# The seam between heads and experts: when the resident weights are signalled, and the reciprocals of the softmax denominators on 128 partitions

## The chip, the cores and the metric

One core of one Trainium2 chip runs the whole program. The metric is the device time of one execution in microseconds (us). The kernel is written engine by engine: TensorE (PE) does matmuls and transposes, VectorE (DVE), ScalarE (ACT) and GpSimd (POOL) work element by element, SyncE (SP) issues most transfers. Engines meet only at semaphores: one engine adds to a semaphore, another waits until it has reached a number.

## The reference

```
xn = layernorm(x)                                   # x: [2, 1024, 512]
# attention: 16 heads of 32, causal, with a linear bias per head
q, k, v = split(xn @ qkv_w.T + qkv_b)
s = softmax(mask(q @ k.T / sqrt(32) + slope * rel)) @ v
s = s @ out_w.T + out_b
# experts: 32 of them, the best 8 of each token, weights renormalised
probs = softmax(xn @ router_w.T); rw, sel = top_k(probs, 8); rw /= sum(rw)
g = silu(sum_e w_e * ((silu(xn @ w_gate[e]) * (xn @ w_up[e])) @ w_down[e]))
out = x + s * g
```

## The kernel before

Every float32 factor of a large product is split into two float16 parts (a first and a second half of its digits), and a product is three float16 matmuls (`three`, L660). The program has four stages.

1. Up to about 200 us: layer norm, the transposes, the projections, the router, and the list of which token goes to which expert.
2. Heads, to 557 us: 32 turns (16 heads times 2 sequences). PE, ACT and DVE compute scores, the exponentials and the values. Beside them DVE, ACT and POOL split the experts' weights, one expert in each turn: ACT makes the first half of the gate and up weights, DVE the second (`split_lo`, L1372, which adds to `w16_lo`), POOL both halves of the down weights (`split_down`, which adds to `wd16_lo`). For 29 experts the halves are stored to DRAM (`w_tab`). The last three splits are those of experts 0, 1 and 2. Their halves are written straight into the three resident slots (`wslot`) from which the expert stage reads and are never stored. The sums of each turn, 32 rows of values and one row of denominators, go to `o_dram` (`store_head`, L484).
3. Experts, from 557 us to 1208 us: 160 blocks of 128 tokens. POOL gathers the tokens of a block from `x_tab` (L1647; up to seven blocks ahead in its program, but the gather of block b waits for the transposes of block b-4), PE transposes them (`turn_block`, L846), ACT copies them (`take_block`, L1080), PE multiplies with the gate and up weights (`gate_up`, 12 matmuls of L660), ACT and DVE make the hidden values (L1085, L1426, L1429, L1090, L1091, L1434, L1435), PE transposes them (`turn_hidden`, L865) and multiplies with the down weights (`down`, 3 matmuls of L660, then L878, L879), DVE scales the result (`weigh`, L1448), and POOL adds it into `y_sum` by an indirect DMA (L1656). POOL's order is gather of block b+7, store of block b; a store waits for the one two blocks before.
4. Output, to the end: the denominators' reciprocals, the experts' sums, the output projection, and the product with the input.

`gate_up` waits for `w_ld`, `down` for `wd_ld`: 16 for each loaded expert. The three resident experts are not loaded, so SP adds 48 to both by hand (L571, L572). The denominators come back from `o_dram` into `rden` (L563), DVE inverts them between the first four blocks and its loop over the others (L1469), and SP stores them (L590) and reads them back, spread over features (L599), for stage 4. SP's order at the seam is written out by hand and runs from top to bottom; an entry that waits holds up all behind it. The sixteen loads into `o_T` (L565, 256 KB each) bring the heads' sums back for stage 4.

Of the kernel before, what the change touches and what calls it, by code (L numbers as in the profile page):

```python
# [21 lines left out]
def attention_times_moe_kernel(nc, x, qkv_w, qkv_b, out_w, out_b, slopes, router_w, w_gate, w_up, w_down, out):  # L22
    B, S, D = x.shape
    H = slopes.shape[0]
    HD = D // H
    E, _, I = w_gate.shape
    P = 128
    T = B * S
    NT = T // P
    C = D // P  # L30
# [16 lines left out]
    WSLOTS = 3  # L47
# [15 lines left out]
    o_dram = nc.dram_tensor("o_sums", [H, HD + 1, T], F32, kind="Internal").ap()  # L63
    rden_dram = nc.dram_tensor("o_rdens", [H, T], F32, kind="Internal").ap()
# [8 lines left out]
    with ExitStack() as ctx:  # L73
# [3 lines left out]
        def sem(name):  # L77
            return ctx.enter_context(nc.semaphore(name))
# [22 lines left out]
        v_flat = v_sb[:, :, :, :].rearrange("p t h d -> p (t h d)")  # L101
# [156 lines left out]

        rb = [v_flat[:, i * D:(i + 1) * D].rearrange("p (c k) -> p c k", c=C) for i in range(4)]
        xr = [v_flat[:, i * D:(i + 1) * D] for i in range(4, 8)]  # L260
        rden = v_flat[0:H, 8 * D:8 * D + T]

        at = 0
        ya = []
# [58 lines left out]
        den_ld = sem("den_ld")  # L323
        rden_ok = sem("rden_ok")
        rden_st = sem("rden_st")
# [22 lines left out]
        w_ld = sem("w_ld")  # L348
        wd_ld = sem("wd_ld")
# [48 lines left out]
        def _(sp):  # L398
# [80 lines left out]
            def store_head(h, b):  # L479
                tok = slice(b * S, (b + 1) * S)  # L480
                sp.wait_ge(o_out, h * 2 + (b + 2))
                o_ = o_dram[bass.ds(h, 1), :, tok].rearrange("h d (i two q) -> (h d) i two q", two=2, q=P)
                for odd in range(2):
                    sp.dma_start(o_[:, :, odd, :], o_sb[b].rearrange("d (i q) -> d i q", q=P)[VW * odd:VW * odd + HD + 1, :, :])\  # L484
                        .then_inc(o_st[b], 16)
# [32 lines left out]
            def four_heads(g, this_expert, first, tail):  # L518

                for l, (hh, b) in enumerate(PAIR):  # L520
                    n, i = g * NL + l, l % 2
                    if not (first and l == 0):
                        sp.wait_ge(w16_lo, n)
                        sp.sem_inc(sp_seen, 1)
                        if not (tail and l > 1):
                            store_gate_up(this_expert + l - 1, 1 - i)
                        if not (tail and l == NL - 1):
                            load_gate_up(this_expert + l + 1 - (E if tail else 0), 1 - i)
                        store_head(g * 2 + (l + 1) // 2 - 1, 1 - b)
                    sp.wait_ge(wd16_lo, n + 1)  # L530
                    if not (tail and l > 0):
                        store_down(this_expert + l, i)
                    if not (tail and l > 1):
                        load_down(this_expert + l + 2 - (E if tail or last_loop and l == NL - 1 else 0), i)
                    if not tail:
                        sp.wait_ge(st_full, n * QT + QT)
                        load_head(g + 1, l)
# [18 lines left out]
            sp.dma_start(slot_tab[:, :, :], slots.rearrange("(p b) j -> p b j", p=P)).then_inc(list_ld, 16)  # L556
            four_heads(H // 2 - 1, (H // 2 - 1) * NL + WSLOTS, False, True)
            sp.wait_ge(w16_lo, HEADS)
            store_head(H - 1, 1)
            for b in range(B):  # L560
                sp.wait_ge(o_st[b], 32 * H + 32)

            sp.dma_start(rden, o_dram[:, HD, :]).then_inc(den_ld, 16)  # L563
            for h in range(H):
                sp.dma_start(o_T[h * HD % P:h * HD % P + HD, h * HD // P, :], o_dram[h, 0:HD, :]).then_inc(ot_ld, 16)  # L565

# [1 line left out]
            for i in range(2):  # L568
                sp.wait_ge(w_st[i], (E - WSLOTS + 1 - i) // 2 * 16)
                sp.wait_ge(wd_st[i], (E - WSLOTS + 1 - i) // 2 * 16)  # L570
            sp.sem_inc(w_ld, 16 * WSLOTS)  # L571
            sp.sem_inc(wd_ld, 16 * WSLOTS)  # L572

            def load_slot(g, s):
                e = g * WSLOTS + s
# [11 lines left out]
                load_slot(E // WSLOTS, s)  # L587

            sp.wait_ge(rden_ok, 1)
            sp.dma_start(rden_dram, rden).then_inc(rden_st, 16)  # L590
            sp.wait_ge(rden_st, 16)

            def load_early(g, q):

# [531 lines left out]
        def _(dve):  # L1126
# [324 lines left out]
            def four_blocks(g, first=False, tail=False):  # L1451
                for q in range(4):
                    b, s = g * 4 + q, q % 2
                    if not (tail and q >= 2):
                        hidden(b + 2, s)
                    if not (tail and q == 3):
                        take_hidden(b + 1, 1 - s)
                    if not (tail and q >= 2):
                        hidden_lo(b + 2, s)
                    weigh(g, q, first)  # L1460
# [4 lines left out]
            hidden_lo(1, 1)  # L1465
            take_hidden(0, 0)
            four_blocks(0, first=True)
            dve.wait_ge(den_ld, 16)
            dve.reciprocal(rden, rden).then_inc(rden_ok, 1)  # L1469
            with dve.Fori(0, NB // 4 - 2) as g:  # L1470
                four_blocks(g + 1)
# [226 lines left out]
```

## Time and profile before

| | |
|---|---|
| time, median of 3 runs | 1302.13 us (1301.21 to 1303.62) |
| the profiled execution: its time, its span | 1304.36 us, 1302.2 us |
| PE busy, DVE, ACT, POOL | 1171.8 us (90%), 838.7 (64%), 696.2 (53%), 786.3 (60%) |
| mean granted clock of TensorE | 0.972 of full speed |
| chain that ended last | PE 59%, DVE 16%, issue 11%, SP's queue 5%, DMA 4% |
| DMA | 275.87 MB, mean 212 GB/s; hardware queue q1 45.4%, software queue q0 33.7% of 16 engines |

The span runs from the first to the last instruction. Busy shares are means over four stages with different limits, so they say little about one place. A row of the chain of waits gives a start, a duration and what was being waited for or done there. The queue q1 carries the transfers that SP issues, q0 the indirect ones of POOL.

### The profile page before, as it was taken

The page shows a single profiled execution, that of the slowest core. Times are in us where ns is not written, and L with a number is a line of the kernel's source. Part 1 is how long each engine was busy: PE and PEld are TensorE (multiplying, and loading weights), DVE is VectorE, ACT ScalarE, POOL GpSimd, SP SyncE. Part 2 cuts the span into 40 slices and gives each one's busy share as a digit, 9 for nine tenths or more (in the row PEclk, how much of TensorE's full clock was granted, in tenths as well). Part 3 has the DMA queues.
Part 4 walks back from the last instruction along what each step waited for, and adds up shares of the span by engine and source line. Part 5 has one row for each costly group of instructions (what it writes and reads, how often), then busy time and mean ns, then how long its engine had stood idle before and what let it go on. Part 6 is the DMA issues. An engine that isn't in the chain of part 4 may idle for free.

```text
span 1302.2 us, 31888 instructions
## 1 busy us (share of the span) xinstructions
PE 1171.8 (90%) x8902; PEld 645.1 (50%) x8903; DVE 838.7 (64%) x2104; ACT 696.2 (53%) x1240; POOL 786.3 (60%) x672
## 2 busy tenths in 40 slices
PE   4898999999999999957999999999999999999465
PEld 3454334454445445434565555555555556555122
DVE  5527848888888888727555555555555555455588
ACT  3654208888888888933444444444444444444121
POOL 5643746777888776433666666666666666665100
PEclk9998999999999999978999999999999999999788
DMA  8339306898889989785899999989989898876686
GB/s 309 137 131 302 122 1 223 277 285 271 265 280 279 281 279 284 214 203 132 196 214 225 225 215 219 215 182 213 226 204 217 217 216 206 163 138 105 147 253 204
DMA packets 138312, 275.87 MB, mean 212 GB/s; under 512 B 20992, under 2 KB 54912, under 8 KB 137728
## 3 DMA queue, kind: packets, MB, share of 16 engines
q1 hardware_dynamic: 98336, 191.35, 45.4%
q0 software_dynamic: 39936, 84.05, 33.7%
q8 instruction: 17, 0.28, 0.1%
q14 instruction: 23, 0.19, 0.0%
HBM read 164.74 MB, written 110.40 MB: 211 GB/s over the span
## 4 chain that ended last, share of the span: by engine, by line
PE 59%; DVE 16%; issue 11%; SPq 5%; DMA 4%; ACT 2%; DVEq 1%; POOL 1%; ACTq 0%; POOLq 0%
PE bank L660 39%; PE bank L846 6%; DVE scratch L1345 5%; PE bank L731 4%; DVE xT_all L1372 3%; PE bank L878 3%; PE bank L879 3%; PE bank L865 2%; SPq L599 1%; DMA scratch<-y_sum 1%; PE bank L773 1%; DVE mn L1345 1%; DVE v_sb L1469 1%; DMA x_parts<-scratch 1%; ACT scratch L1027 1%
## 5 line engine op out<-in xcount | busy, mean ns | idle before, releaser
L660 PE MATMUL bank<-xT_all,scratch 128*128 x2400 | 474.2, 340 | 12.0 <-SPq L571 10.1
L1656 POOL DMA_INDIRECT y_sum<-scratch,row_idx x160 | 254.0, 1587 | 176.9 <-DVE scratch L1448 88.2
L660 PEld LDWEIGHTS bank<-xT_all,scratch 128*128 128x128 f16 x2400 | 224.5, 98 | 143.3 <-issue 21.7
L1426 DVE SCALAR_TENSOR_TENSOR scratch<-scratch,bank 128x192 f32<-128x192 f32 x160 | 56.6, 354 | 246.8 <-ACT scratch L1085 246.7
L1345 DVE CUSTOM_DVE_ANT_0 scratch<-bank,scratch 128x1024 f32<-128x1024 f32 (+7 forms) x256 | 190.7, 754 | 37.1 <-PE bank L731 31.2
L1027 ACT ACTIVATE scratch<-bank,k_bias 128x1024 f32<-128x1024 f32 (+7 forms) x256 | 185.4, 738 | 48.2 <-PE bank L773 19.8
L1647 POOL DMA_INDIRECT scratch<-x_parts,tok_idx x160 | 161.6, 1010 | 63.5 <-issue 32.5
L1080 ACT ACTIVATE scratch<-bank 128x1024 f16<-128x1024 f16 x160 | 163.8, 1024 | 48.9 <-PE bank L846 44.9
L773 PE MATMUL bank<-scratch 128*64 128x128 f32 (+3 forms) x960 | 177.4, 426 | 5.7 <-ACT scratch L1027 3.2
L1607 POOL DMA_INDIRECT slot_list<-o_all x128 | 135.5, 1059 | 35.0 <-issue 34.9
L1085 ACT ACTIVATE scratch<-bank 128x192 f32<-128x192 f32 x160 | 52.9, 331 | 159.7 <-PE bank L660 159.7
L1090 ACT ACTIVATE scratch<-scratch 128x128 f16<-128x128 f32 x160 | 49.5, 310 | 147.5 <-DVE scratch L1429 147.5
L1448 DVE TENSOR_SCALAR scratch<-bank,slot_w 128x512 f32<-128x512 f32 x160 | 118.9, 743 | 2.4 <-PE bank L879 1.5
L846 PEld LDWEIGHTS bank<-identh,scratch 128*128 128x128 f16 x1280 | 79.1, 98 | 64.9 <-issue 42.8
L846 PE MATMUL bank<-identh,scratch 128*128 128x128 f16 x1280 | 98.6, 220 | 9.3 <-DMA scratch<-x_parts,tok_idx 3.8
L660 PE MATMUL bank<-xT_all,wT 128*128 128x512 f16 x384 | 92.3, 396 | 1.6 <-issue 0.8
L1627 POOL TENSOR_TENSOR xT_all<-wT,xT_all 128x512 f16<-128x512 f32 x64 | 89.4, 1418 | 0.0
L660 PE MATMUL bank<-wT,scratch 128*128 128x512 f16 x192 | 54.4, 445 | 38.4 <-DVE scratch L1490 38.4
L1624 POOL CAST xT_all<-wT 128x512 f16<-128x512 f32 x64 | 38.9, 635 | 78.5 <-ACT wT L1022 78.5
L773 PEld LDWEIGHTS bank<-scratch 128*64 128x64 f32 x960 | 63.7, 136 | 34.4 <-ACT scratch L1027 17.9
L1434 DVE TENSOR_TENSOR scratch<-scratch 128x128 f16<-128x128 f32 x160 | 46.8, 293 | 47.5 <-ACT scratch L1091 47.4
L1372 DVE SCALAR_TENSOR_TENSOR xT_all<-wT,xT_all 128x768 f16<-128x768 f32 x64 | 74.4, 1166 | 4.0 <-ACT xT_all L1015 4.0
(166 smaller groups left out, 1729.7 us busy)
## 6 DMA issues: line engine op xcount, KB each, us to landing
w_parts<-xT_all SPq DMA_DIRECT2D x29, 768.0 KB
xT_all<-w_parts SPq DMA_DIRECT2D x29, 768.0 KB, 5.7
w_parts<-xT_all SPq DMA_DIRECT2D x29, 512.0 KB, 5.6
xT_all<-w_parts SPq DMA_DIRECT2D x29, 512.0 KB, 7.4
wT<-in_L_ffn_w_gate_dram SPq DMA_DIRECT2D x32, 384.0 KB, 4.9
wT<-in_L_ffn_w_up_dram SPq DMA_DIRECT2D x32, 384.0 KB, 5.6
y_sum<-scratch SPq DMA_DIRECT2D x4, 2176.0 KB, 8.8
qk_parts<-scratch SPq DMA_DIRECT2D x64, 128.0 KB, 1.8
```

The costliest lines, as they stand in the source:

```text
L660: ins = pe.matmul(o, aT(i), b(j), start=first and k == 0, stop=last and k == 2, **kw)
L773: ins = pe.matmul(bank[VW * odd:VW * (odd + 1), 6 + l % 2, i // 2 * P:512], v_cur[l % 2][:, j, :], p_[:, i - j:QT - j:2, :], start=(j == 0 ...
L846: ins = pe.transpose(t[:, c, :], xg[q][:, c * P:(c + 1) * P], identh[:, :])
L1027: act.activation(pr[j % 2][:, 0:S - j * P], bank[:, 2 + 2 * (j % 2):4 + 2 * (j % 2), :].rearrange("p a k -> p (a k)")[:, 0:S - j * P], ACT ...
L1080: act.activation(xb[s].rearrange("p c q -> p (c q)"), bank[:, s, :].bitcast(F16), ACT.Copy).then_inc(xb_ok, 1)
L1345: dve.tensor_tensor_reduce(tb[:, at_:at_ + keys], s_[:, 0:keys], alibi[hh][:, S - keys:S], -1.0 / SS, 3.0e38, ALU.add, ALU.min, mn[:, i:i ...
L1372: ins = dve.scalar_tensor_tensor(out=to, in0=raw, scalar=SW, in1=h, op0=ALU.mult, op1=ALU.subtract)
L1448: dve.tensor_scalar(ysb[q], bank[:, 4 + q % 2, :], slot_w[:, bass.ds(g * 4 + q, 1)], None, ALU.mult)\
L1607: pool.indirect_dma_start(slots, bass.IndirectOffsetOnAxis(ap=place[:, c:c + 1].bitcast(U32), axis=0), payload[:, c, :], None).then_inc(li ...
L1627: ins = pool.tensor_tensor(slot_d[to][:, k, 1, :], raw, slot_d[to][:, k, 0, :], ALU.subtract)
L1647: pool.indirect_dma_start(xg[q], None, x_tab, bass.IndirectOffsetOnAxis(ap=tok_idx[:, b:b + 1].bitcast(U32), axis=0))\
L1656: pool.indirect_dma_start(y_sum[b % 2], bass.IndirectOffsetOnAxis(ap=row_idx[:, b:b + 1].bitcast(U32), axis=0), ysb[b % 4], None, compute_ ...
```

## The change

Two edits, in three places. First, SP adds 48 to `w_ld` and `wd_ld` right after it has seen the last `w16_lo` (the `wd16_lo` of that turn it has waited for just before), ahead of the last head's store; before, this stood behind the store, its wait, the load of the denominators, the sixteen loads into `o_T`, and the waits for the stores to `w_tab`. Second, the 16 x 2048 denominators lie on 128 partitions as 128 x 256: partition a*16 + h holds head h's tokens a*256 to a*256 + 255. They are loaded and stored by eight DMAs instead of one each, and the reciprocal goes over 256 columns instead of 2048. The tile moves to another free part of `v_sb`.

```diff
-        rden = v_flat[0:H, 8 * D:8 * D + T]
+        NR = H * T // P
+        rden = v_flat[:, T * C:T * C + NR]
...
             sp.wait_ge(w16_lo, HEADS)
+            sp.sem_inc(w_ld, 16 * WSLOTS)
+            sp.sem_inc(wd_ld, 16 * WSLOTS)
             store_head(H - 1, 1)
             for b in range(B):
                 sp.wait_ge(o_st[b], 32 * H + 32)
-            sp.dma_start(rden, o_dram[:, HD, :]).then_inc(den_ld, 16)
+            for a in range(P // H):
+                sp.dma_start(rden[a * H:(a + 1) * H, :], o_dram[:, HD, a * NR:(a + 1) * NR]).then_inc(den_ld, 16)
...
-            sp.sem_inc(w_ld, 16 * WSLOTS)
-            sp.sem_inc(wd_ld, 16 * WSLOTS)
...
             sp.wait_ge(rden_ok, 1)
-            sp.dma_start(rden_dram, rden).then_inc(rden_st, 16)
-            sp.wait_ge(rden_st, 16)
+            for a in range(P // H):
+                sp.dma_start(rden_dram[:, a * NR:(a + 1) * NR], rden[a * H:(a + 1) * H, :]).then_inc(rden_st, 16)
+            sp.wait_ge(rden_st, 16 * (P // H))
...
-            dve.wait_ge(den_ld, 16)
+            dve.wait_ge(den_ld, 16 * (P // H))
             dve.reciprocal(rden, rden).then_inc(rden_ok, 1)
```

SP's program at the seam, before (`v_sb<-o_sums` is the load of the denominators, `o_all<-o_sums` those into `o_T`; additions to a semaphore have no row of their own here, and the 48 are added behind the waits of L583's row):

```order
L484 DMA o_sums<-scratch 33x4x128 [waits o_out,w16_lo,wd16_lo]
L484 DMA o_sums<-scratch 33x4x128
L563 DMA v_sb<-o_sums 16x2048 [waits o_st1,o_st0]
L565 DMA o_all<-o_sums 32x2048 x16
L583 UNCONDITIONAL_BRANCH [waits w_st1,wd_st1,wd_st0,o_out,w_st0]
```

The same place in the changed kernel, whose lines are numbered a little higher:

```order
L486 DMA o_sums<-scratch 33x4x128 [waits wd16_lo,w16_lo,o_out]
L486 DMA o_sums<-scratch 33x4x128
L568 DMA v_sb<-o_sums 16x256 [waits o_st1,o_st0]
L568 DMA v_sb<-o_sums 16x256 x7
L570 DMA o_all<-o_sums 32x2048 x16
L586 UNCONDITIONAL_BRANCH [waits w_st1,wd_st0,wd_st1,w_st0,o_out]
```

The 48 are now added ahead of the first of these rows, between its wait for `w16_lo` and its wait for `o_out`; seven more loads stand ahead of the sixteen. On DVE, at the end of the first four blocks, before:

```order
L1435 TENSOR_TENSOR scratch<-scratch 128x64
L1448 TENSOR_SCALAR scratch<-bank,slot_w 128x512 [waits y_full]
L1469 RECIPROCAL v_sb<-v_sb 16x2048 [waits den_ld]
L1470 UNCONDITIONAL_BRANCH
L1470 ISA
L1426 SCALAR_TENSOR_TENSOR scratch<-scratch,bank 128x192 [waits tanh_ok]
```

And in the changed kernel:

```order
L1439 TENSOR_TENSOR scratch<-scratch 128x64
L1452 TENSOR_SCALAR scratch<-bank,slot_w 128x512 [waits y_full]
L1473 RECIPROCAL v_sb<-v_sb 128x256 [waits den_ld]
L1474 UNCONDITIONAL_BRANCH
L1474 ISA
L1430 SCALAR_TENSOR_TENSOR scratch<-scratch,bank 128x192 [waits tanh_ok]
```

Nothing moves on DVE; only the shape of one instruction differs. PE, ACT and POOL keep every instruction and its place.

## Rows read from the trace of the kernel before

**Rows 1.** Window 700 to 800: us, PE, PEld, DVE, ACT, POOL, PEclk, DMA share, GB/s.

```profile
700.00:800.00 100.00, 98.71 (x721) 58.34 (x721) 54.01 (x156) 46.88 (x104) 67.12 (x52) 1.00 0.91 217
```

**Rows 2.** The chain that ended last, at the seam: start us, us, what.

```profile
556.78 0.70 DVE scratch L1379
...
557.89 3.33 DMA o_sums<-scratch
...
561.67 0.42 SPq L565
...
569.31 0.42 SPq L565
```

**Rows 3.** Timeline of PE at the seam: start, duration, work, [idle before <-releaser].

```profile
559.44 0.62 PE L846 MATMUL bank<-identh,scratch 128*128 128x128 f16 x8 [0.92 <-DMA scratch<-x_parts,tok_idx]
570.13 3.97 PE L660 MATMUL bank<-xT_all,scratch 128*128 x12 [10.07 <-SPq L571]
...
574.39 2.11 PE L660 MATMUL bank<-xT_all,scratch 128*128 x12
```

**Rows 4.** Timelines of ACT and POOL at the seam and the first blocks.

```profile
558.60 1.02 ACT L1080 ACTIVATE scratch<-bank 128x1024 f16<-128x1024 f16 x1 [2.47 <-issue]
...
557.07 0.96 POOL L1647 DMA_INDIRECT scratch<-x_parts,tok_idx  x1 [0.30 <-issue]
...
578.23 1.07 POOL L1647 DMA_INDIRECT scratch<-x_parts,tok_idx  x1 [2.45 <-PE bank L846]
583.08 1.64 POOL L1656 DMA_INDIRECT y_sum<-scratch,row_idx  x1 [3.79 <-DVE scratch L1448]
```

**Rows 5.** Windows of half a microsecond, for the granted clock; columns as in rows 1.

```profile
560.00:560.50 0.50, 0.06 (x2) 0.00 (x0) 0.00 (x0) 0.41 (x1) 0.50 (x1) 0.77 0.99 281
...
614.50:615.00 0.50, 0.50 (x3) 0.24 (x2) 0.00 (x0) 0.00 (x0) 0.50 (x1) 0.61 0.79 131
```

**Rows 6.** Timeline of DVE around the reciprocal.

```profile
593.86 0.27 DVE L1435 TENSOR_TENSOR scratch<-scratch 128x64 f16<-128x64 f32 x1
594.06 0.74 DVE L1448 TENSOR_SCALAR scratch<-bank,slot_w 128x512 f32<-128x512 f32 x1
594.72 12.93 DVE L1469 RECIPROCAL v_sb<-v_sb 16x2048 f32<-16x2048 f32 x1
```

**Rows 7.** Timeline of PE around the reciprocal; L865 comes once in each block.

```profile
593.07 0.61 PE L846 MATMUL bank<-identh,scratch 128*128 128x128 f16 x8
...
595.47 0.33 PE L865 MATMUL bank<-identh,scratch 128*128 128x128 f16 x3
...
609.34 0.50 PE L865 MATMUL bank<-identh,scratch 128*128 128x128 f16 x3 [9.37 <-DVE scratch L1435]
...
615.72 0.33 PE L865 MATMUL bank<-identh,scratch 128*128 128x128 f16 x3
...
623.01 0.33 PE L865 MATMUL bank<-identh,scratch 128*128 128x128 f16 x3
...
631.17 0.33 PE L865 MATMUL bank<-identh,scratch 128*128 128x128 f16 x3
```

**Rows 8.** Us from issue to landing of L565 (16), the gathers and the stores (160 each).

```profile
DMA to landing us min/median/max: 5.8/10.6/17.9
...
DMA to landing us min/median/max: 3.8/5.8/10.6
...
DMA to landing us min/median/max: 2.7/5.5/10.2
```

**Rows 9.** DMA queues (packets, MB, share) in 581:582 us, then q0 in 700:800 us.

```profile
q1 hardware_dynamic: 19, 0.12, 55.0%
q0 software_dynamic: 19, 0.08, 32.7%
...
q0 software_dynamic: 5857, 13.70, 69.4%
```

**Rows 10.** SP's waits at the end of the expert stage: total us, times, longest us.

```profile
SPq L616 <- DMA y_sum<-scratch,row_idx: 108.6, 1, 108.6
```

## The prediction

> **What bounds the kernel now.** The page gives PE the largest busy share; I read the windows of the expert stage to see whether that holds there. Of 100 us PE is busy for 98.7 at full clock, while DVE is busy for 54 and POOL for 67 [rows 1]. So a microsecond by which PE starts this stage earlier, or by which it is held up less in it, should reach the end, as long as no other resource runs out. The DMA engines, at a share of 0.91 there [rows 1], are the one that could.
>
> Then I looked for places where PE stands still, in the chain of waits and in PE's timeline. There are two. At the seam PE has the transposes of the first two blocks done by 560.06, then idles for 10.07 us until SP's addition at L571 [rows 3]. What SP does meanwhile is in the chain: the last output of the heads is copied at 556.78, its store lands 3.33 us after 557.89, and then sixteen loads are issued one after the other, from 561.67 to 569.73 [rows 2]. None of this makes the weights. The second place is DVE's reciprocal, 12.93 us from 594.72 [rows 6], during which PE idles for 9.37 us before L865 at 609.34 [rows 7].
>
> **Term 1, the signal.** It now follows the last `w16_lo`, which comes before the copy at 556.78 (DVE does it after that split), so at about 557. What ends last for `gate_up(0)` is then something else: ACT's copy of block 0, 558.60 + 1.02 = 559.62 [rows 4], and PE's own second set of transposes, 559.44 to 560.06 [rows 3]. Between them and the matmuls PE reads the expert's number from memory, which no row prices where PE has not run ahead. Its bounds: nothing, and about 1 us (a 0.92 us gap is all there is between the two sets of transposes, and that one waits for a gather). I take 0.3: PE starts at 560.4 instead of 570.13, which is **9.7 us**.
>
> The clock could add to this. The twelve matmuls at 570.13 took 3.97 us, the next twelve at 574.39 took 2.11 [rows 3]. The first ran at the lower level, 1.2 GHz. But the slice 560.0 to 560.5 already shows a mean clock of 0.77 [rows 5], so the fall to the lower level came at about 560.27, before PE had idled long: the thin work of the seam itself brought it about (two sets of transposes of 0.6 us). That work is not changed. I count nothing here; the other bound is 1.9 us.
>
> What is behind the first block moves along, if its tokens are there. Block 2's gather was issued at 557.07 [rows 4], gathers land 3.8 to 10.6 us after issue [rows 8], and with nothing but head stores ahead of it I take the low end: 561, needed at 564.
>
> **Term 2, the reciprocal.** 2048 columns took 12.93 us, 6.3 ns a column, so 256 columns take about 1.6 us. No row shows a reciprocal this wide on 128 partitions. The bounds are 1.6 us, if the length goes by columns, and 12.9, if it goes by elements, which are as many as before. L1448 beside it takes 0.74 us for 512 columns on all 128 partitions [rows 6], so an instruction's partitions work side by side, and I take the columns, 1.6. Is it hidden? It moves DVE's next work by 1.6 us at most, by less where DVE would have waited for ACT anyway. In the block before, L1435 ended at 594.13 and PE began L865 at 595.47 [rows 6, 7]: 1.3 us of cover. So it costs between 0 and 0.3 us, and I take nothing; without that cover it would cost up to 1.6.
>
> What PE loses now: from L865 at 595.47 to L865 at 615.72 there are two blocks, 20.25 us [rows 7]. The second of them (609.34 to 615.72, 6.38 us) ran partly at the lower clock, which came back only in the slice at 614.5 [rows 5]. The same two places of the loop one turn on, 623.01 to 631.17, take 8.16 us [rows 7]. The term is 20.25 - 8.16 = **12.1 us**.
>
> **Term 3, eight DMAs for one, twice.** SP issues a load in about 0.46 us (sixteen in 8.06, [rows 2]). Seven more delay the sixteen `o_T` loads by 3.3 us; these are first read in stage 4, hundreds of microseconds later. The denominators must land before DVE asks at about 585; issued from 561.3 to 565, they land by 576 even at the worst landing of a gather. The stores come after SP's last weight load, and SP then idles 108.6 us before it is needed [rows 10]. Seven more issues and a longer wait for them vanish there. Cost: nothing.
>
> **Term 4, what an earlier start collides with.** The sixteen loads move 4.2 MB and occupy the DMA engines until the last lands, 569.31 + 17.9 = 587.2 [rows 2, 8]. In the kernel before, PE stood still for much of that, and the first store to `y_sum` came at 583.08 [rows 4], when they were nearly through. Now the loads run from 565 to 590 at least, and the first store comes at 573.3. In steady state the software queue takes 69.4% of the engines [rows 9]. Beside the loads it got 32.7%, with as many packets as the other queue but smaller ones [rows 9]. With some 40% of the engines instead of 69% for 20 us the gathers and stores fall behind by 20 x (1 - 40/69) = 8 us. The cushion: block b+7 is gathered behind the store of block b-1, four blocks ahead of its transposes, 16 us; less 2.9 of POOL's own issue and 5.8 of landing [rows 8] leaves 7 us. So a stall of about 1 us, and some more where the first reloaded weights join in at 584. Bounds: 0, and 6 (the landing is 10.6 and not 5.8). I take **1.5 us**, near the lower end, because stores may lag without holding PE (four result buffers).
>
> The Trainium skill ("DMA: Bandwidth & Descriptors", section "Queues, rings and completion order") says that each DMA engine goes round the queues it has work for, packet by packet; the 19 packets of each queue in one microsecond agree with that [rows 9]. The same page, in "Anatomy of one DMA", puts a transfer at a fixed 2.0 us plus its bytes at 436 GB/s, by which a 256 KB gather would be an estimated 2.6 us and the stall nothing, 1280.3 in all; the trace shows 3.8 to 10.6 us, so the row decides.
>
> **The sum.** 9.7 + 12.1 - 1.5 = 20.3 us. The profiled execution (1304.36) would go to 1284.1; it was 2.2 us above the median of the runs. Against the median: 1302.1 - 20.3 = **1281.8**.
>
> **Rivals.**
> (a) The clock stays up or comes back at once at the seam: 1.9 more, and little stall: 1278.4 to 1279.9. For it: the start at 560.4 falls right at the fall of the clock; whether it falls may differ between executions. Against it: the thin work that led to the fall stays.
> (b) The software queue is starved. The gather of block 7, issued at 578.23, moves to 568.4 [rows 4]. If it and all behind it land only after the loads, at about 592.5, where its transposes are due at 593.07 - 9.7 = 583.4 [rows 7], PE stalls 9.1 us and restarts at the lower clock, 2.3 more (6.38 against 4.08, the mean of two blocks in [rows 7]): 21.8 - 11.4 = 10.4 us gained, 1291.7. Anything between 3 and 12 us of stall belongs here, 1284.5 to 1292. For it: in [rows 8] the worst landing is near twice the median. Against it: in 581 to 582 the software queue did get its third.
> (c) One half of the change doesn't do what it says. The signal does not free PE, since another wait of the seam ends as late (a gather of blocks 2 to 5): then only the reciprocal counts, 1302.1 - 12.1 = 1290.0. Or the reciprocal stays at 12.9: 1302.1 - 9.7 = 1292.4. Against it: the releaser of the 10.07 us is SP alone, and PE takes up the second block's matmuls right behind the first's [rows 3].
> (d) Slower: the clock of the first blocks stays at the lower level. A block at that level costs 6.38 us against 4.08 [rows 7], 2.3 more; 21.8 us are gone with the tenth block, and 12 such blocks make 1307.9. That decides only if PE is fed so thinly that the clock doesn't recover. Against it: at both restarts it was back within 5.5 us of dense work [rows 3, 5].
>
> **How the numbers follow.** A change of 0.2%, 2.6 us, is about what a measurement of this kernel tells from none. Forecast, 1280 to 1284.5: 0.60. (a) 0.13. (b) 0.18. (c) 0.05. (d) 0.02, and 0.02 for something that eats all of it. The range from 1277.5 to 1288 leaves out half of (b), (c) and (d), 0.18. Faster 0.97, same 0.01, slower 0.02.
>
> **What would show it.** Term 1: PE's first L660 of this stage starts near 560.4 and has no SP as releaser; its twelve matmuls take near 4.0 us (2.1 for rival a). Term 2: a reciprocal of 1.6 us and no gap before L865 after block 4. Term 4: waits of L846 for a gather between 580 and 600, 0 to 3 us together; more is (b). The expert stage's last store should come 20 us earlier and stage 4 be unchanged. The prediction is wrong if the steady blocks slow down (DMA share at 1.0 past 600), or if PE waits at the first block for something I took to be ready.

## The result and the profile after

| | before | changed |
|---|---|---|
| median | 1302.88 us (4 runs, 1301.21 to 1304.27) | 1290.89 us (4 runs, 1289.97 to 1293.39) |
| profiled execution: time, span | 1304.36, 1302.2 us | 1290.16, 1288.0 us |
| granted clock of TensorE, mean | 0.972 | 0.979 |

The ratio is 0.9912, with a 95% interval of 0.9892 to 0.9931. The kernel is 12.0 us faster where 20.3 were forecast. The median lies outside the stated range (1277.5 to 1288.0).

The changed kernel's timeline of PE at the seam, the counterpart of [rows 3]:

```profile
558.15 0.62 PE L850 MATMUL bank<-identh,scratch 128*128 128x128 f16 x8 [0.87 <-DMA scratch<-x_parts,tok_idx]
559.43 3.64 PE L664 MATMUL bank<-xT_all,scratch 128*128 x12 [0.66 <-issue]
562.91 0.61 PE L850 MATMUL bank<-identh,scratch 128*128 128x128 f16 x8
563.36 2.11 PE L664 MATMUL bank<-xT_all,scratch 128*128 x12
```

The wait of 10.07 us for SP is gone; 0.66 us of PE's own issue is left. The twelve matmuls still run mostly at the lower clock (3.64 us against 2.11). DVE at the reciprocal, the counterpart of [rows 6]:

```profile
582.75 0.74 DVE L1452 TENSOR_SCALAR scratch<-bank,slot_w 128x512 f32<-128x512 f32 x1
583.41 1.74 DVE L1473 RECIPROCAL v_sb<-v_sb 128x256 f32<-128x256 f32 x1
585.07 0.29 DVE L1430 SCALAR_TENSOR_TENSOR scratch<-scratch,bank 128x192 f32<-128x192 f32 x1
```

1.74 us instead of 12.93. But PE stands still just behind it, for another reason (the same timeline of PE, further on):

```profile
584.22 0.33 PE L869 MATMUL bank<-identh,scratch 128*128 128x128 f16 x3
...
588.61 0.62 PE L850 MATMUL bank<-identh,scratch 128*128 128x128 f16 x8 [2.99 <-DMA scratch<-x_parts,tok_idx]
589.10 3.31 PE L664 MATMUL bank<-xT_all,scratch 128*128 x12
592.20 0.53 PE L869 MATMUL bank<-identh,scratch 128*128 128x128 f16 x3
```

The transposes of block 8 (blocks counted from 0 here, as in the prediction) wait for their gather, and the matmuls behind them run at the lower clock: 7.98 us from one L869 to the next. The chain that ended last goes through that gather:

```profile
573.74 0.30 issue
574.04 14.45 DMA scratch<-x_parts,tok_idx
588.49 0.13 issue
588.61 0.62 PE bank L850 x8
```

This gather was issued on time, right behind the first store and 17.4 us after the first L850, as in the kernels below that have no such wait. It was slow to land: 14.45 us, where the worst gather of before took 10.6. POOL's timeline, of which its row is the first, shows what fell behind after it:

```profile
574.04 1.00 POOL L1651 DMA_INDIRECT scratch<-x_parts,tok_idx  x1 [0.30 <-issue]
576.15 1.59 POOL L1660 DMA_INDIRECT y_sum<-scratch,row_idx  x1 [1.12 <-DVE scratch L1452]
578.05 1.00 POOL L1651 DMA_INDIRECT scratch<-x_parts,tok_idx  x1 [0.30 <-issue]
585.47 1.60 POOL L1660 DMA_INDIRECT y_sum<-scratch,row_idx  x1 [6.41 <-DMA y_sum<-scratch,row_idx]
587.37 0.99 POOL L1651 DMA_INDIRECT scratch<-x_parts,tok_idx  x1 [0.30 <-issue]
591.45 1.58 POOL L1660 DMA_INDIRECT y_sum<-scratch,row_idx  x1 [3.09 <-DMA y_sum<-scratch,row_idx]
```

The third store waits 6.41 us for the first to land (13.1 us after its issue), and the gather behind it, block 10's, is as late. The fifth store comes at 595.84, while DVE had its data ready at 587.4: a **store lag** of 8.4 us, where every block around here has 0.8 in the kernel before. The windows show with what the stores compete (columns as in [rows 1]), and SP's timeline shows the first reload of weights arriving in the middle:

```profile
575.00:580.00 5.00, 5.00 (x39) 3.14 (x38) 2.94 (x9) 2.83 (x5) 2.63 (x3) 1.00 1.02 233
580.00:585.00 5.00, 5.00 (x39) 3.05 (x38) 3.57 (x7) 2.14 (x5) 0.00 (x0) 1.00 1.06 278
585.00:590.00 5.00, 2.01 (x17) 1.12 (x16) 2.07 (x7) 1.19 (x3) 2.59 (x2) 0.99 1.05 307
590.00:595.00 5.00, 5.00 (x28) 2.77 (x27) 1.90 (x6) 1.38 (x5) 2.58 (x2) 0.67 1.05 295
```

```profile
564.54 7.82 SPq L570 DMA_DIRECT2D o_all<-o_sums  x16
582.26 0.36 SPq L517 DMA_DIRECT2D xT_all<-w_parts  x1
```

From 575 to 595 the DMA engines have no free time (a share of 1.02 to 1.06). How little of them POOL's transfers got is in the rows of the DMA queues (packets, MB, share), first for 565 to 585 us, then for 576 to 580 us:

```profile
q0 software_dynamic: 360, 1.01, 23.9%
...
q0 software_dynamic: 49, 0.08, 11.1%
```

**Counting by blocks.** The start of the experts moves by a microsecond or two from trace to trace, so below every kernel is counted from its own first L846 (L850) of the expert stage to the L865 (L869) of the 1st, 13th, 31st, 131st and 160th block, read from PE's timeline. "Lag" is the time from the end of L1448 to the issue of the store, for the fifth block. "Gather waits" are those of PE for gathers in the whole stage.

| kernel | 1st | 13th | 31st | 131st | 160th | lag, us | gather waits, us | median, us |
|---|---|---|---|---|---|---|---|---|
| before | 18.4 | 76.9 | 145.8 | 531.5 | 644.0 | 0.8 | 3.8 | 1302.9 |
| before, second trace | 18.5 | 76.8 | 145.9 | 534.6 | 646.5 | 0.8 | 2.7 | |
| changed | 8.6 | 58.4 | 130.7 | 517.6 | 629.1 | 8.4 | 7.5 | 1290.9 |
| changed, second trace | 8.7 | 59.8 | 130.0 | 523.9 | 640.8 | 8.7 | 20.7 | 1296.6 |
| signal alone | 8.5 | 66.7 | 135.5 | 522.1 | 634.3 | 0.8 | 5.3 | 1293.1 |
| reciprocal alone | 21.8 | 67.6 | 137.1 | 525.0 | 636.1 | 0.8 | 2.5 | 1294.5 |
| loads late, together | 8.6 | 54.8 | 123.4 | 509.6 | 631.4 | 0.8 | 11.0 | 1295.5 |
| loads spread | 8.6 | 55.0 | 129.0 | 524.4 | 639.4 | 0.8 | 20.6 | 1302.9 |
| eight loads more | 8.6 | 63.6 | 134.2 | 523.1 | 633.7 | 11.2 | 12.3 | 1295.5 |
| first weights late | 8.5 | 58.4 | 131.8 | 524.0 | 638.2 | 5.6 | 14.6 | 1294.8 |
| four wide loads | 8.4 | 71.4 | 148.5 | 535.4 | 646.0 | 9.5 | 15.4 | 1310.2 |
| loads late, paced | 8.6 | 55.0 | 124.5 | 510.0 | 622.4 | 0.8 | 3.1 | 1287.7 |
| eight at the seam, eight paced | 8.6 | 55.0 | 124.3 | 510.0 | 619.4 | 0.8 | 0.8 | 1285.5 |
| paced, reciprocal as before | 8.7 | 66.9 | 135.9 | 522.8 | 634.4 | 0.8 | 2.6 | 1295.1 |

In the first pair of traces the changed kernel is 18.5 us ahead at the 13th block, 15.1 at the 31st, 14.9 at the 160th. The sum of terms 1 and 2 is 21.8. The kernels below with both edits and none or eight of the narrow loads at the seam (four wide ones are another case) are 21.9 to 22.1 us ahead at the 13th block, so the changed kernel had lost 3.4 us of it there, at block 8, and lost the rest by the 31st. Its output stage, from the last store's issue to the end, took 96.0 us against 94.0.

### The profile page after: what moved, and what is told of

The parts are those of the page before. It is cut to its first block, busy times and chain, and to the rows that moved or that the text cites. A ratio compares the mean times of both kernels' runs of the same rounds, so it can differ in the third digit from the quotient of the medians.

```text
span 1288.0 us, 31901 instructions
## 1 busy us (share of the span) xinstructions
PE 1168.0 (91%) x8902; PEld 643.8 (50%) x8903; DVE 826.2 (64%) x2104; ACT 695.9 (54%) x1240; POOL 785.2 (61%) x672
## 4 chain that ended last, share of the span: by engine, by line
PE 55%; DVE 16%; issue 13%; DMA 7%; SPq 3%; POOL 2%; ACT 2%; DVEq 1%; ACTq 0%; POOLq 0%
PE bank L664 36%; PE bank L850 6%; DVE scratch L1349 5%; PE bank L735 4%; DMA scratch<-x_parts,tok_idx 3%; DVE xT_all L1376 3%; PE bank L883 2%; PE bank L882 2%; PE bank L869 2%; SPq L603 2%; DMA y_sum<-scratch,row_idx 1%; PE bank L777 1%; DVE mn L1349 1%; POOL y_sum L1660 1%; DVE stats L1152 1%
## 5 line engine op out<-in xcount | busy, mean ns | idle before, releaser
L1611 POOL DMA_INDIRECT slot_list<-o_all x128 | 135.2, 1057 | 35.1 <-issue 35.1
L1089 ACT ACTIVATE scratch<-bank 128x192 f32<-128x192 f32 x160 | 52.8, 330 | 149.6 <-PE bank L664 149.6
L850 PEld LDWEIGHTS bank<-identh,scratch 128*128 128x128 f16 x1280 | 78.1, 98 | 71.3 <-issue 50.3
L850 PE MATMUL bank<-identh,scratch 128*128 128x128 f16 x1280 | 98.2, 220 | 14.6 <-DMA scratch<-x_parts,tok_idx 7.5
```

The costliest lines, as they stand in the source:

```text
L850: ins = pe.transpose(t[:, c, :], xg[q][:, c * P:(c + 1) * P], identh[:, :])
L1611: pool.indirect_dma_start(slots, bass.IndirectOffsetOnAxis(ap=place[:, c:c + 1].bitcast(U32), axis=0), payload[:, c, :], None).then_inc(li ...
```

## The experiments

They ran on three chips, four kernels beside runs of the kernel before on each, whose medians were 1302.6, 1306.8 and 1304.5 us; ratios are to those.

**The two halves apart.** The signal alone:

```diff
             sp.wait_ge(w16_lo, HEADS)
+            sp.sem_inc(w_ld, 16 * WSLOTS)
+            sp.sem_inc(wd_ld, 16 * WSLOTS)
             store_head(H - 1, 1)
...
-            sp.sem_inc(w_ld, 16 * WSLOTS)
-            sp.sem_inc(wd_ld, 16 * WSLOTS)
```

> The early signal alone, the reciprocal as before (16 x 2048). Theory A (the sixteen o_T loads and the first weight load hold back POOL's gathers and stores, a debt that the two standstills of the kernel before hid): PE starts the experts at about 560 and the debt builds up, but the 12.9 us reciprocal gives time to pay it off, so the signal keeps most of its worth, 8 to 10 us: 1293 to 1295. Rival B (the signal was mis-sized, its time is lost again at the seam whatever the loads do): under 4 us, 1299 or more.

Measured: 1293.07 us, ratio 0.993 (0.9908 to 0.9952). The lag is 5.9 us at the third block and 7.6 at the fourth, nearly as in the changed kernel (8.0), and back at 0.8 at the fifth, behind the reciprocal; up to the 15th block it stays at 0.8 to 1.0. PE's waits in this kernel's expert stage:

```profile
PE bank L865 <- DVE scratch L1435: 6.2, 2, 5.3
PE bank L846 <- DMA scratch<-x_parts,tok_idx: 5.3, 3, 3.1
```

The gather of block 8 is late here too (3.1 us), but its wait falls into the time of the reciprocal, whose own wait shrinks from 9.4 to 5.3 us. At the 13th block the signal is worth 76.9 - 66.7 = 10.2 us. Theory A.

The reciprocal on 128 partitions alone (the changed kernel, the two additions put back to where they were):

> The reciprocal on 128 partitions alone, the signal where it was. Theory A: PE stands still for 10 us at the seam as before, so the loads are mostly through by the first store; POOL's store lag stays under 3 us and the term keeps its worth of 12.1 us: about 1291, as much as both edits together. Rival B: the same 1291, since the signal is worth nothing. Rival C (the pause of the reciprocal was what let POOL and the DMA engines keep up, and without it the stage falls back in any case): 6 us or less, 1297 or more.

Measured: 1294.53 us, ratio 0.9941 (0.992 to 0.9963), between the two expectations. The expectation overlooked something that the first column shows, 21.8 us instead of 18.4, and PE's timeline too:

```profile
570.90 4.02 PE L664 MATMUL bank<-xT_all,scratch 128*128 x12 [12.96 <-SPq L574]
```

The eight loads of the denominators stand ahead of the signal in this order, so PE waits 12.96 us for SP instead of 10.07. From the 1st to the 13th block it needs 45.8 us instead of 58.5, which is 12.7 us for the reciprocal; from the first to the 131st 503.2 instead of 513.1, or 516.1 in the second trace of before, 9.9 to 12.9. In the whole time, 12.1 less those 3.4 would be 8.7; 8.1 were measured. The pause of the reciprocal was thus of little use once PE starts late: rival C has no support.

**The loads moved away.** The sixteen `o_T` loads behind the early loads of the output stage:

```diff
-            for h in range(H):
-                sp.dma_start(o_T[h * HD % P:h * HD % P + HD, h * HD // P, :], o_dram[h, 0:HD, :]).then_inc(ot_ld, 16)
...
             for q in range(4):
                 load_early(0, q)
+            for h in range(H):
+                sp.dma_start(o_T[h * HD % P:h * HD % P + HD, h * HD // P, :], o_dram[h, 0:HD, :]).then_inc(ot_ld, 16)
             sp.wait_ge(y_ok, NB + 2)
```

> Both edits, and the sixteen o_T loads issued together after the early loads of the output stage, at about 1090 us, instead of at the seam. Theory A: in the first 25 blocks the store lag stays under 3 us and PE waits for no gather; the full sum of both edits comes, some 20 us, less up to 4 us if the loads now hold back the last blocks (DMA share there 0.78): 1281 to 1286. Rivals B and C: the place of the loads changes nothing, 1291.

Measured: 1295.49 us, ratio 0.9938 (0.9913 to 0.9962), slower than either expectation. Up to the 131st block all is as theory A says: 509.6 us, 21.9 ahead of before. Then the burst does in its new place what it did in the old, PE standing still for 10.2 us (windows of this kernel, then PE's waits from 1080 to 1140 us):

```profile
1090.00:1100.00 10.00, 2.46 (x18) 1.25 (x16) 2.37 (x7) 0.92 (x4) 2.58 (x2) 0.86 1.02 270
1100.00:1110.00 10.00, 9.26 (x55) 5.25 (x54) 2.56 (x8) 3.17 (x6) 2.58 (x2) 0.79 1.04 267
```

```profile
PE bank L851 <- DMA scratch<-x_parts,tok_idx: 10.2, 3, 7.5
```

The same loads spread over the first twelve reloads of weights, four for every three (`load_heads(c, q)` loads head 4c + q):

```diff
+            with sp.Fori(0, C) as g:
+                for s in range(WSLOTS):
+                    load_slot(g + 1, s)
+                    load_heads(g, s)
+                load_heads(g, 3)
+            with sp.Fori(0, E // WSLOTS - 1 - C) as g:
+                for s in range(WSLOTS):
+                    load_slot(g + (1 + C), s)
```

> Both edits, and the o_T loads spread over the first twelve loads of expert weights, four for every three. Theory A: no burst anywhere, 1280 to 1283. Rivals B and C: 1291.

Measured: 1302.90 us, ratio 0.9985 (0.9961 to 1.001). Both expectations were wrong, theory A in its "no burst anywhere": here each load stands right behind 1.28 MB of weights and makes that burst longer. To the 13th block it is as good as the others (55.0); then the lag rises to 3.7 at the 17th and 7.1 at the 25th, and PE waits 20.6 us for gathers in all. So the place beside the weights is worse than the seam.

**More, and later.** Eight further loads at the seam, into a free part of `v_sb` that nobody reads:

```diff
+            for h in range(H // 2):
+                sp.dma_start(v_flat[h * HD % P:h * HD % P + HD, 8 * D + h * HD // P * T:8 * D + (h * HD // P + 1) * T],
+                             o_dram[h, 0:HD, :]).then_inc(ot_ld, 16)
...
-            dve.wait_ge(ot_ld, 16 * H)
+            dve.wait_ge(ot_ld, 24 * H)
```

> The changed kernel with eight further loads of heads' sums behind the sixteen, into a free tile that nobody reads (extra work; half as much again). Theory A, the debt: the traces so far, counted from the first transposes of the expert stage to those of block 31, give 123.4 us with no such loads there and 130.7 with sixteen, so 0.46 us for each; eight more make 134 to 136, and the whole 1293 to 1296. Rival D (only the coincidence of the loads' tail with the first weight load costs; more loads of the same sort are absorbed): 131 and 1291.

Measured: 134.2 us to the 31st block, as theory A says, and the lag at the fifth block is 11.2 us. The time, 1295.53 us, lies in theory A's range too, but its ratio (0.9906, 0.9873 to 0.9939) is that of the changed kernel (0.9912 and, below, 0.9931): the medians don't tell 24 loads from 16, only the counts of one trace each do, and by the 131st block 523.1 us lies between the changed kernel's 517.6 and 523.9.

The first reload of weights held back until ten blocks are done:

```diff
+            sp.wait_ge(y_full, 12)
+
             def load_slot(g, s):
```

> The changed kernel, but the first reload of weights waits until ten blocks are done (about 610 us) instead of five (582), so that it doesn't meet the tail of the sixteen loads; it is needed at about 630. Theory A (total DMA work counts): the gather of block 7 lands earlier, PE's first wait of 3.0 us shrinks, but the debt comes back with the moved load; block 31 at 129 to 131 us from the first transposes, 1290 in all. Rival D (the coincidence costs): block 31 at 124 to 126, 1285.

Measured: 131.8 us to the 31st block, a little beyond theory A's 129 to 131; 1294.79 us (four runs from 1286.5 to 1303.2, ratio 0.9887, 0.9838 to 0.9936), too wide to tell it from the changed kernel. PE's wait for the gather of block 8 is 2.6 us instead of 3.0 and the lag of the fifth block 5.6 instead of 8.4, but the count to the seventh block is nearly the same (35.1 us against 35.5), and the load costs as much later. Rival D is out by the counts: the coincidence with the weights is a small part of it.

**The form of the loads.** Four loads over 128 partitions:

```diff
-            for h in range(H):
-                sp.dma_start(o_T[h * HD % P:h * HD % P + HD, h * HD // P, :], o_dram[h, 0:HD, :]).then_inc(ot_ld, 16)
+            for c in range(C):
+                sp.dma_start(o_T[:, c, :], o_dram[4 * c:4 * c + 4, 0:HD, :]).then_inc(ot_ld, 64)
```

> The changed kernel, the same 4.2 MB of heads' sums in the same place, but as four loads over 128 partitions instead of sixteen over 32. The narrow ones move 221 to 232 GB/s with the DMA engines at a share of 1.0; weight loads, over 128 partitions, went at 300 to 400 GB/s. Theory A (what counts is the time they take from the DMA engines): if the wide form is as fast as the weight loads, the debt falls from 18.6 us of DMA time to about 13, and SP is done issuing earlier; block 31 at 126 to 129 us, 1286 to 1289. Rival E (bytes count, not the form): 130.7 and 1291.

Measured: 1310.19 us (1.0043, 1.0011 to 1.0075), slower than before, and outside both expectations. Windows of this kernel, and the landing times of its 29 larger weight loads (min, median, max):

```profile
565.00:570.00 5.00, 4.24 (x35) 2.68 (x33) 2.09 (x8) 3.00 (x7) 1.07 (x2) 1.00 0.43 108
570.00:575.00 5.00, 4.85 (x35) 2.60 (x34) 2.77 (x9) 2.12 (x6) 2.24 (x2) 1.00 0.49 110
```

```profile
DMA to landing us min/median/max: 4.4/6.1/52.8
```

The DMA engines are busy at a share of 0.43 to 0.49 and move 110 GB/s instead of 220, and a weight load behind the four takes 52.8 us. From 565 to 575 us SP's queue q1 took 21.4% of the engines, near 4 in 16: a few of them would be carrying the four loads. The Trainium skill ("DMA: Bandwidth & Descriptors", section "Why a DMA increments its semaphore by 16 and not by 1") says that a transfer is split over the largest number of engines, up to 16, that divides the slowest dimension of both sides. The source's is 4 here, the tile's 128. That agrees with the shares, but the trace doesn't show single engines. Whether bytes or DMA time count was not answered by this run.

**Paced.** The loads behind the last weight load, one for each finished block:

```diff
             for q in range(4):
                 load_early(0, q)
+            for h in range(H):
+                sp.wait_ge(y_full, NB - 21 + h)
+                sp.dma_start(o_T[h * HD % P:h * HD % P + HD, h * HD // P, :], o_dram[h, 0:HD, :]).then_inc(ot_ld, 16)
             sp.wait_ge(y_ok, NB + 2)
```

> Both edits, the sixteen loads moved behind the last weight load and paced, one for each finished block from about 1095 us on. Issued together there they cost some 9 us (from block 130 to 140: 50.1 us against 40.5). Theory A (a burst costs what the free share of the DMA engines can't take; the share there is 0.75 to 0.78): 0 to 4 us, 1283 to 1287. Rival F (each load costs PE its own DMA time wherever it stands beside blocks): 9 us or more, 1291 and above.

Measured: 1287.68 us, ratio 0.9848 (0.9815 to 0.9881). From the 131st to the 160th block it takes 112.4 us, against 112.5 in the kernel before and 121.8 with the loads together: the sixteen cost nothing there that shows beside the scatter (109.4 to 112.5 us in the kernels with none or eight there and no lag). The time is 0.7 us above theory A's range and well below rival F's. Over the whole stage it is 644.0 - 622.4 = 21.6 us ahead of before.

**Second traces, and a dose of eight.**

> The kernel before, for a second trace. The output stage, from the last store's issue to the end, was 94.0 us in its first trace and 96.0 to 99.8 in those of all other kernels. Theory A (the change does nothing there, it only varies): this trace shows 95 to 98 us; the count from the first transposes of the expert stage to those of block 131's hidden values is again 531 to 533 us. Rival G (the earlier end of the experts or the eight stores of the reciprocals lengthen the output stage): 94 again.

Measured: 1311.63 us, one run; 534.6 us to the 131st block, 3 us more than the first trace; the output stage 99.5 us. Both lie a little beyond theory A's ranges, so the scatter is larger than it had. The output stage varies from 94.0 to 99.5 in one and the same kernel, and its 96.0 in the changed kernel's trace says nothing of the change. Rival G is out.

> The changed kernel, for a second trace and more times beside those of the two below. Theory A: the store lag reaches about 8 us by the fifth block again, PE waits for gathers for 5 us or more in the whole stage, and the count to block 131 is 516 to 520 us; the time 10 to 14 us below the kernel before.

Measured: 1296.61 us over 12 runs (1287.1 to 1305.9), ratio 0.9931 (0.9904 to 0.9957), 7.9 us below the kernel before where 10 to 14 were expected. The profiled execution is one of the long ones (span 1302.5 us): the lag keeps coming back, with a mean of 3.4 to 4.7 us in every ten blocks up to the 140th and 8.0 us at the 131st, and PE waits for gathers for 20.7 us in all; to the 131st block 523.9 us, beyond the expected 516 to 520.

Half of the loads at the seam, half paced:

> The changed kernel with eight of the sixteen loads at the seam and eight paced behind the last weight load. Theory A, that each load costs a like part: to block 131 with 0, 16 and 24 loads at the seam 510, 517.6 and 523.1 us; with eight 513 to 515; the whole 1287 to 1290. Rival H (a threshold: the cushion of four blocks swallows eight loads and only what goes beyond it costs): 510 to 511.

Measured: 1285.49 us (five runs, 1283.7 to 1288.0), ratio 0.9851 (0.9827 to 0.9874), 510.0 us to the 131st block. On one chip it is 11.1 us below the changed kernel's median, and the only difference is that eight loads have moved away from the seam. Rival H is right, and the "like part for each load" of theory A wrong: eight loads at the seam cost nothing. POOL's timeline at the same blocks as above (the first row is the gather of block 9, as the one at 578.05 is there):

```profile
579.85 1.00 POOL L1655 DMA_INDIRECT scratch<-x_parts,tok_idx  x1 [0.30 <-issue]
582.51 1.60 POOL L1664 DMA_INDIRECT y_sum<-scratch,row_idx  x1 [1.66 <-DVE scratch L1456]
584.41 0.99 POOL L1655 DMA_INDIRECT scratch<-x_parts,tok_idx  x1 [0.30 <-PE bank L854]
586.13 1.58 POOL L1664 DMA_INDIRECT y_sum<-scratch,row_idx  x1 [0.73 <-issue]
```

The third store waits for DVE's data and not for an earlier store. PE's waits for gathers in the whole stage, in the second trace of the changed kernel and in this one:

```profile
PE bank L850 <- DMA scratch<-x_parts,tok_idx: 20.7, 15, 3.7
```

```profile
PE bank L854 <- DMA scratch<-x_parts,tok_idx: 0.8, 1, 0.8
```

The paced loads with the reciprocal as before:

> The early signal and the paced loads, with the reciprocal as before (16 x 2048). With no burst beside it the signal should keep all of its worth and the reciprocal be a term of its own: theory A: 11 to 12.5 us more than with the reciprocal on 128 partitions, 1298 to 1300, and to block 131 521 to 522 us. If instead the pause of the reciprocal is of use to POOL and the DMA engines even so (rival C), the difference is under 8 us.

Measured: 1295.14 us, ratio 0.9925 (0.9902 to 0.9948). To the 131st block 522.8 us, to the 160th 634.4, 12.0 more than with the reciprocal on 128 partitions; at the 13th block it is 11.9 more (66.9 against 55.0). Its median is 7.5 us above that of the paced kernel, but the two ran on different chips; against the kernel before of each chip they are 9.4 and 19.1 us ahead, 9.7 apart. So the counts bear out theory A's 11 to 12.5, and the times fall short of it, between the two expectations.

## Why the prediction was wrong

**Term 1, the signal: right.** 9.7 us forecast, 18.4 - 8.6 = 9.8 measured; the first column is 8.4 to 8.7 in every kernel with the early signal. The clock fell at the seam as assumed and gave back 0.3 us (3.64 for 3.97). Rival (a) did not happen. PE's issue took 0.66 us, inside the bounds.

**Term 2, the reciprocal: right.** 1.74 us on 128 partitions, 1.6 forecast; the length goes by columns. Worth 12.1 us by forecast, 11.9 between the paced kernels at the 13th block and 12.0 at the 160th, though 9.7 by the times. Terms 1 and 2 add up: 21.8 forecast, 21.9 in the paced kernel at the 13th block and 21.6 at the 160th, where two traces of one kernel differ by 2.5, so that the last agreement is in part luck.

**Term 3, the further DMAs: right for this change.** They cost 3.4 us only where they stand ahead of the signal, in the reciprocal alone. Sixteen issues in 8.06 us are 0.50 us each and not 0.46, and the eight loads took 4.45 us in the changed kernel, which nobody waited for.

**Term 4, the collision: the kind of cost was right and its size wrong.** The step that failed is "the gathers and stores fall behind by 8 us. The cushion ... leaves 7 us. So a stall of about 1 us", taken at 1.5 us with bounds 0 and 6. It measured, against the kernels with at most eight loads at the seam (509.6 to 510.0 us at the 131st block), 7.6 us in one trace and 13.9 in the other. In the times, 21.8 less the 12.0 measured is 9.8 us. The lag came out at 8.4 and 8.7 us for 8 forecast, but in part by luck: it was worked out with "some 40% of the engines" for the software queue, which is in no row. The microsecond of [rows 9] has 32.7%, by which the sum gives 10.6 us, and from 565 to 585 us of the changed kernel the queue got 23.9%, by which it gives 13.1. Two parts of the step were wrong.

First, the landing. The upper bound used 10.6 us, the worst gather of before, issued at 574.82 beside the loads alone. In the changed kernel the gather of block 8 stood behind a store that itself took 13.1 us to land, and took 14.5 us. That is the wait of 2.99 us and, with the slower clock behind it, the 3.4 us lost by the 13th block (58.4 against 55.0). No lag was in it: the gather was issued on time.

Second, and more, a lag swallowed by the cushion was taken as paid. It was not: a cushion only puts off the wait. POOL needs 3.2 us a block for its two issues and PE 3.9, so it gains at most 0.7 us a block, and only while the DMA engines, at a share of 0.9, are not busy with weights. In the changed kernel's trace the lag was down to 2.0 us at the ninth block and then 6.0 at the 15th and 5.5 at the 19th, after the reloads at 605 and 625 us; waits for gathers came again at 636 and 650. In the second trace it lasted over 130 blocks.

Why did the kernel before not pay? It had the same sixteen loads. The signal alone against the paced kernel with the reciprocal as before tells: 522.1 and 522.8 us at the 131st block, so with a pause of the reciprocal behind them the sixteen loads cost nothing. The reciprocal alone tells the same of the pause at the seam: from the 1st to the 31st block it needs 115.3 us, and the two kernels with paced loads and both edits 115.7 and 115.9. Each edit took away one of two standstills in which POOL and the DMA engines caught up; either standstill alone was enough. So neither edit alone has this cost, and the two together do. Together they bring 9.8 and 12.0 us, less 7.6 or more.

**The rivals.** The median lies in the range given to (b), 1284.5 to 1292, at 0.18. Its picture, a software queue that is starved until the loads are through, was nearer to the traces than the forecast's: from 576 to 580 us the queue got 11.1% of the engines in the changed kernel and no packet at all in the kernel before, though block 6's gather of 574.82 was then under way. [rows 9] showed only the tail of the loads. But it put the stall at block 7, which didn't wait, and at 9.1 us where block 8 waited 3.0, and it had no word of what came after. (c) is excluded by either half's own gain, (d) by the clock, back within one block. The expected signs of the profile ("waits of L846 between 580 and 600, 0 to 3 us together") were met to the letter and were not enough: the lag of POOL's stores was the thing to watch. Two others told the truth. The last store came 16.2 us earlier and not 20. And the steady blocks did slow down: from the 13th to the 31st 72.3 us, against 68.9 in the kernel before and 69.3 with eight loads at the seam, though at a mean DMA share of 0.88 from 600 to 700 us and not at 1.0.

**What stays open.** Why the lag dies out soon after the 31st block in one execution and lasts beyond the 131st in another is not settled. Both traces start alike up to the fifth block (8.4 and 8.7 us). The changed kernel's 12 runs on one chip spread over 18.8 us, the kernel before's 17 over 11.9, and the five with eight loads at the seam over 4.2, so it seems to hang on small differences while the lag lives; this was argued, not tried. Why the software queue gets so little beside the loads is open too. The second part of the explanation (POOL catches up at 0.7 us a block at best) is arithmetic from rows, and agrees with the lags, but no run changed POOL's pace.

**The better version.** Both edits with eight loads at the seam and eight paced at the end: 1285.5 us, 0.9851 of before, where the changed kernel has 1296.6 and 0.9931 on the same chip.

## What to carry to other kernels

A standstill of the bound engine is also the time in which its suppliers catch up. Before taking one away, look for bursts that lie in it: here sixteen loads that nobody needed for 600 us. When two such pauses go at once, cost the burst against the sum of what is left and not against each.

Count a queue's lag and not only the waits of the engine that it feeds. A buffer four blocks deep hides a lag of 8 us for some blocks, but the debt stays until there is spare capacity, and in a stage at a DMA share of 0.9 that takes tens of blocks. A transfer that isn't urgent goes where the share is low, in single pieces that wait for progress, and not beside another burst.

## What the runs showed that was not expected

- A gather of 256 KB landed after 15.0 us at worst in the changed kernel, against 10.6 before, with q1 and q0 both loaded (three kinds of transfer at once); 15.4 in its second trace.
- The same 4.2 MB cost nothing paced at a share of 0.98 (1100 to 1160 us, PE busy for 99%), 9 us in one burst where the share had been 0.8, and about 14 us in sixteen pieces each behind a reload of weights.
- Sixteen loads of 32 partitions filled all DMA engines (a share of 0.99 at 227 GB/s from 561 to 580 us of the kernel before); four of 4 x 32 rows used them to less than half (0.43 to 0.49 at 110 GB/s).
